# Moving one pair's slot transposes and products in a scan kernel's tail, and more filler products

## The diff under test

In the text program there are 8 fillers in the first layer behind the transposes of the third sequence (they wait for two copied key projections in place of four), and behind the last layer 11 in place of 5 and 4 in place of 2. In the scan program the first pair's softmax transposes move from between the two halves of the last output products into unit 22 of the last pair, in place of 6 fillers, and write other banks; the copy to d_tok moves behind the last unit's cstate; the slot products of the first pair take the old place of the transposes, with 3 fillers among them; 5 fillers stand where they were, and 2 more behind the token logits. The output products of the last pair now wait for the copies out of the banks.

```diff
-                def keep_busy(l, n):
+                def keep_busy(l, n, copied=B):
-                    pe.wait_ge(s_ke, B * (l + 1))
+                    pe.wait_ge(s_ke, B * l + copied)
...
                     attn_x_transposed(g + 2)
+                    if l == 0:
+                        keep_busy(l, 8, 2)
                     scores_by_key(g, 0)
...
-                        keep_busy(l, 5)
+                        keep_busy(l, 11)
                         pe.wait_ge(f_g, 2 * (g + 2) + 2)
                         front.to_channels(pe, 0, bank[3], bank[4])
-                        keep_busy(l, 2)
+                        keep_busy(l, 4)
...
 # back_op(j, seg)
                         pe.wait_ge(K["e"], j)
+                        if j:
+                            pe.wait_ge(K["ct"], j)
+                            pe.wait_ge(K["dT"], j)
...
 # tail_c_transposed(j)
-                        pe.wait_ge(K["ct"], j)
+                        pe.wait_ge(s_in, UNITS * NPAIR)
...
 # back_T3(j)
                         pe.wait_ge(K["cd"], j + 1)
-                        pe.wait_ge(s_in, UNITS * NPAIR - 1)
-                        pe.wait_ge(s_cs, UNITS * NPAIR - 1)
...
-                            nc.tensor.transpose(pb[0][0:SLOTS, c:c + r], cexp[0:r, 2, i, :], ident[0:r, 0:r])
-                            last = nc.tensor.transpose(pb[2][:, i * SLOTS:(i + 1) * SLOTS], dexp[:, 1, c:c + P], ident[0:SLOTS, 0:SLOTS])
+                            nc.tensor.transpose(pb[6][0:SLOTS, c:c + r], cexp[0:r, 2, i, :], ident[0:r, 0:r])
+                            last = nc.tensor.transpose(pb[5][:, i * SLOTS:(i + 1) * SLOTS], dexp[:, 1, c:c + P], ident[0:SLOTS, 0:SLOTS])
...
 # back_x(j)
                                 last = nc.tensor.matmul(out, zn_i[:, s, lo:hi], d_tok[0:N_IMG, 2 + s, :], start=False, stop=True)
+                                if s + m < 2:
+                                    keep_busy(pb[3], 1)
...
 # TensorE's scan_steps
-                        fill = {21: 3, 22: 6, 23: 2}
+                        fill = {21: 3, 23: 2}
...
+                            if last_pair and n == 22:
+                                back_T3(j - 1)
...
 # TensorE's tail
                     back_op(NPAIR - 1, 0)
-                    back_T3(NPAIR - 2)
+                    back_x(NPAIR - 2)
                     back_op(NPAIR - 1, 1)
...
                     tail_factor_rows(NPAIR - 1)
-                    back_x(NPAIR - 2)
+                    keep_busy(pb[3], 5)
                     back_token_logits(NPAIR - 1)
+                    keep_busy(pb[3], 2)
                     tail_d_transposed(NPAIR - 1)
...
 # ScalarE's back_ct(j) and VectorE's back_dtok(j) read the new banks
-                            last = nc.scalar.copy(c_all[row:row + SLOTS, :], pb[0][0:SLOTS, i * T:(i + 1) * T])
+                            last = nc.scalar.copy(c_all[row:row + SLOTS, :], pb[(6, 0)[j]][0:SLOTS, i * T:(i + 1) * T])
...
-                        nc.vector.tensor_copy(d_tok[:].rearrange("p i k -> p (i k)"), pb[2][:, 0:4 * SLOTS]).then_inc(K["dT"], 1)
+                        nc.vector.tensor_copy(d_tok[:].rearrange("p i k -> p (i k)"), pb[(5, 2)[j]][:, 0:4 * SLOTS]).then_inc(K["dT"], 1)
...
 # VectorE's scan_steps, behind the unit's cstate
+                            if last_pair and n == UNITS - 1:
+                                back_dtok(j - 1)
...
                     back_yg(NPAIR - 1, 1)
-                    back_dtok(NPAIR - 2)
```

## What the kernel has to compute

```python
# scan: 16 states for each of 192 channels
s = s * jnp.exp(dt_e * A) + dt_e * B_tt * u_t[..., None]
y = jnp.sum(C_tt * s, axis=-1) + D * u_t
...
y = y * jax.nn.sigmoid(v)
h = h + y @ Wo + bo
...
# slots: logits of normalised tokens z against 32 slots
logits = z @ slots
d = softmax(logits, over tokens);  c = softmax(logits, over slots)
X = d.T @ z            # slot inputs: the "slot products"
Y = experts(X)         # down, gelu, up
out = h + c @ Y
```

## Baseline

| what | value |
|---|---|
| median of 3 runs | 423.35 us (421.26 to 423.38) |
| the profiled execution | 424.64 us, span of its slowest core 422.4 us |
| spans of the 8 cores | 415.6 to 422.4 us |
| granted TensorE clock, mean of a core | 0.956 (the slowest core) to 0.973 |
| TensorE busy | 361.3 us, 86% |
| VectorE busy | 334.9 us, 79% |
| ScalarE busy | 232.7 us, 55% |
| GpSimd busy | 169.1 us, 40% |

### One profiled run, no edit

The page is one execution under the profiler, slowest core; times in us unless marked ns, Lnnn a source line. Parts: engine busy times, 40 slices in busy tenths (PEclk is TensorE's granted clock), DMA queues, the critical chain, the costliest instruction groups (busy, mean ns, idle before and its releaser), DMA issues. The chain is left out here.

```text
span 422.4 us, 10631 instructions; the slowest of 8 cores (415.6 to 422.4 us)
## 1 busy us (share of the span) xinstructions
PE 361.3 (86%) x4083; PEld 265.0 (63%) x4083; DVE 334.9 (79%) x811; ACT 232.7 (55%) x506; POOL 169.1 (40%) x193
## 2 busy tenths in 40 slices
PE   2799869988779878898877998878899999699995
PEld 1488656768657677676776767755565555365463
DVE  3569753869798887987788886986899998999852
ACT  1701245958868678587685775944655532343142
POOL 3420024452176531455224454253165875465300
PEclk9999996999999999999999999995799999999976
DMA  6988347654510575203515004000000000000001
GB/s 117 156 211 192 90 121 165 150 151 120 134 24 4 152 185 126 59 4 100 149 42 114 4 2 98 2 1 0 2 0 2 1 2 0 0 2 0 2 0 49
DMA packets 17705, 28.83 MB, mean 68 GB/s; under 512 B 3208, under 2 KB 11761, under 8 KB 17656
## 3 DMA queue, kind: packets, MB, share of 16 engines
q1 hardware_dynamic: 17272, 27.65, 27.0%
q0 software_dynamic: 192, 0.39, 1.6%
q10 hardware_dynamic: 192, 0.11, 0.1%
HBM read 27.53 MB, written 0.50 MB: 66 GB/s over the span
## 5 line engine op out<-in xcount | busy, mean ns | idle before, releaser
L2251 POOL TENSOR_TENSOR y<-y,cstate 128x328 f32<-128x328 f32 x47 | 57.8, 1229 | 48.1 <-DVE cstate L2189 48.0
L959 POOL TENSOR_TENSOR shift<-key_bias,neg_max 128x384 bf16<-128x384 bf16 x64 | 55.5, 895 | 51.0 <-DVE neg_max L784 51.0
L1940 ACT ACTIVATE decay<-dt,a_neg 128x326 f32<-128x326 f32 x48 | 27.0, 565 | 46.8 <-DVE state L2181 46.0
L1603 PE MATMUL bank<-u,wC 128*128 128x328 f16 (+1 forms) x240 | 41.6, 304 | 8.2 <-DVE cstate L2189 8.0
L2181 DVE TENSOR_TENSOR_SCAN state<-decay,inp 128x328 f32<-128x328 f32 x48 | 42.3, 882 | 0.5 <-ACT decay L1940 0.3
L1603 PE MATMUL bank<-u,wB 128*128 128x328 f16 (+1 forms) x240 | 41.8, 305 | 0.0
L1603 PEld LDWEIGHTS bank<-u,wC 128*128 128x128 f16 (+1 forms) x240 | 21.2, 97 | 24.8 <-DVE cstate L2189 16.7
L626 ACT ACTIVATE probsT<-txt_scores 128x768 f32<-128x768 f32 x32 | 26.0, 811 | 19.2 <-PE txt_scores L429 18.4
L784 DVE TENSOR_REDUCE neg_max<-txt_scores 128x6 f32<-128x768 f32 x32 | 29.2, 946 | 4.3 <-PE txt_scores L412 4.3
L1603 PEld LDWEIGHTS bank<-u,wB 128*128 128x128 f16 (+1 forms) x240 | 23.3, 98 | 12.5 <-issue 2.2
L944 POOL TENSOR_TENSOR rstd<-var_eps,half 128x1 f32<-128x1 f32 x16 | 10.5, 653 | 48.3 <-DVE var_eps L754 48.3
(11 more groups left out here) (344 smaller groups left out, 937.8 us busy)
## 6 DMA issues: line engine op xcount, KB each, us to landing
tok_w<-in_tok_w SPq DMA_DIRECT2D x5, 729.0 KB
w_qkv_raw<-in_wqkv SPq DMA_DIRECT2D x10, 240.0 KB
w_raw<-in_w SPq DMA_DIRECT2D x12, 192.0 KB
w_raw<-in_w SPq DMA_DIRECT2D x4, 576.0 KB
stage<-in_wB SPq DMA_DIRECT2D x12, 192.0 KB
stage<-in_wC SPq DMA_DIRECT2D x12, 192.0 KB
w_qkv_raw<-in_wqkv SPq DMA_DIRECT2D x4, 480.0 KB
w_raw<-in_w SPq DMA_DIRECT2D x4, 384.0 KB
```

What stands on the lines that cost most here:

```text
L959: nc.gpsimd.tensor_tensor(shift[:, r], key_bias[:, g % B:g % B + 1, :].to_broadcast([P, 3, S]), neg_max[:, r].unsqueeze(2).to_broadcast([P ...
L1603: last = nc.tensor.matmul(bank[:, 0:W2T], w[0:r, a, n * P:(n + 1) * P], u16[0:r, j, b, :], start=(k == 0), stop=(k == len(PASSES) - 1))
L1940: nc.scalar.activation(decay[:, n % 2, :, 1:], dt[:, j, segment(n)].rearrange("p (s t) -> p s t", s=2)[:, :, 1:], ACT.Exp, scale=a_neg[:, ...
L2251: nc.gpsimd.tensor_tensor(total, total, cstate[:, n % 2, :], ALU.add).then_inc(s_acc, 1)
```

## Measured

The edit cost 2.8% of the run time.

The changed kernel takes 435.82 us, the kernel before 424.25 us in the same comparison; the ratio is 1.0277, with an interval of 1.0237 to 1.0316. It is slower by 11.6 us. The profiled execution took 435.12 us, with spans of 422.3 to 432.9 us over the cores. In these readings a tail is the time from the start of a core's last cstate to the end of its span.

A forecast was written before the change was run, and what follows sets the result against it. The prediction took TensorE to bound the kernel in three stretches at a lower granted clock. It summed 423.35 - 4.5 - 2 + 3.9 - 0.3 = 420.5 us, range 416 to 427.

The forecast's parts named there:

- 3.9 for the wait and the order: Tail: second half of the last output products starts 3.9 us later, near 401.0, behind the d_tok copy and slot products.
- 6.5 us from the fillers in the text program: Slow-clock stretches at scan start and in early text layers: fillers holding the clock give back 4.5 and 2 us.
- strongest rival: Clock falls at the scan's start all the same, only the tail's 3.9 us remain: about 427 us; slower had chance 0.30.
- the condition that they hold the clock: Text program: if fillers hold TensorE's clock, the 14 us stretch at scan start gives back at most 7 us.
- The 4.5 us that it set for such a core: Start of the scan program: gain taken from the 14 us slow-clock stretch, at most 7 us.
- Leaving the slot products' old place: Tail: the old place lay beside VectorE's softmax work, so leaving it saves next to nothing.
- The 0.3 us from fillers in that place: Slot products' old place in the tail: fillers may shorten the last slow-clock stretch by 0.3 us net.

## Review

### Why the prediction was wrong

The prediction was 420.5 us, faster; the kernel took 435.82 us, against 424.25 before. Of the 15.3 us between the two, about 9 lie in the tail, the time from a core's last cstate to its end: it grew by 12.5 us on the slowest core, where the prediction had 3.6 (3.9 for the wait and the order, less 0.3). The rest is a gain that did not come, 6.5 us from the fillers in the text program.

The main cause of the loss is TensorE's clock in the tail. The change makes the first half of the last output products wait for a copy that stands behind the last scan unit. TensorE idles 3.4 us there, and its granted clock falls from 1.00 (2.4 GHz) to 0.50 (1.2 GHz) as the tail begins, where nearly every step waits for TensorE. With 14 filler products in that gap and nothing else altered, the changed kernel took 427.08 us, 8.7 us less. With nothing but a wait for the last scan unit at that place added to the kernel before, it took 432.55 us, 8.2 us more than without, and on the one core of eight where the clock held, the tail grew by 2.1 us only, against 6.4 to 7.6 us on the others. The rest of the loss is order: with the gap filled and the clock held the changed kernel is still 0.9% above the kernel before.

Point by point:

- That the tail pays because the first half waits and the slot products run ahead of the second half: right, and the size too. The prediction set 3.9 us for the later start of the second half; with the gap filled, so at full clock, it was 4.1 us.
- The step that failed is the price of that wait. The prediction costed the wait and everything behind it at the durations of the kernel before, at full clock, so the lower clock stood in its sum as nothing. It had itself said that each slow stretch follows gaps or small products, but applied that only to the gaps that the change fills, not to the one that it opens. Eight products of 2.01 us took 3.14, the second half began 9.1 us behind the last cstate in place of 1.9, and the way from there to the end grew from 25.4 to 30.6 us. Its strongest rival, 427 us, had the order without the clock, and no gain from the text program; the run with the gap filled came to 427.08 us. So that rival had the order right and missed the clock too.
- The fillers among the slot products were counted once. They stand in a function that is called for both pairs, so there are six, not three, each some 0.3 us on the path at full clock and 0.4 to 0.54 at half. Without them the changed kernel took 430.75 us, 5.1 us less.
- The 6.5 us from the fillers in the text program did not come. They do go into waiting time: the gap at the end of the text program shrank from 1.46 to 0.17 us. But alone they gave 423.36 us against 423.72, no difference, and the condition that they hold the clock was not met: it still fell in the text layers on all eight cores. The prediction read the slowest core as if it stood for all. Before, a long fall of the clock at the start of the scan was on two cores only, whose last cstate came at 394.4 and 395.2 us, against 388.2 to 390.8 on the others. The 4.5 us that it set for such a core lie within this difference. With the fillers alone that fall was shorter, 6.8 us at most in place of 13.7, but the slowest core still had it and started its last cstate at 396.3 us; why it came no sooner there stays open. The metric is the slowest core, so a gain on the others doesn't show in it.
- Leaving the slot products' old place was worth nothing, as predicted, since VectorE's softmax runs beside it: it is 9.8 us from the start of the second half to the transposes of that softmax, before the change and with the gap filled. The 0.3 us from fillers in that place did not show: the last stretch at 0.50 in which TensorE works is 10.2 us long on seven of eight cores of the changed kernel, as on all eight before.

The Trainium skill, page "TensorE: Matmul & The Clock Gate", section "What's actually happening", says that the throttled state is the default and that activity releases it. The traces agree: 0.50 behind 3.43 us of idling, 1.00 with fillers in the same place. But the return took its time here: the slowest core of the changed kernel stayed at 0.50 for 17.1 us with TensorE busy throughout.

What stays open: with the copy moved one unit earlier (426.95 us) the gap was only 1.4 to 1.5 us, and the clock still fell for 10 us or more at the start of the tail on two of eight cores. The fillers of the last unit but one are gone there too, in favour of transposes; whether they would hold it wasn't tried. Nor does any run show why the clock held on one of eight cores behind the same wait.

### What to carry to other kernels

A new wait on TensorE is priced with its clock: before moving a dependency, look at how long TensorE will idle and how much work at TensorE's pace stands behind it, since that work may run at half the clock. If the wait can't be avoided, put filler products into it; here 3 us of fillers were worth 8.7 us. And judge what fillers give by all cores, not by the profile of the slowest one.

### What the runs showed of the hardware that was not expected

With the wait added to the kernel before, TensorE idled 2.92 us on every core; behind that the clock fell to 0.50 on seven of the eight and held 1.00 on the eighth, with the same program and the same gap. Once it had fallen, it stayed at 0.50 for 17.1 us on the slowest core of the changed kernel, though TensorE was busy in every stretch of it.
